# First attention: the order of Q projection, turned copies and batch work within a step

**Profiler page.** How to read it: one execution, slowest core, us unless ns; L and a number is a source line. 1 busy time by engine, 2 the same in 40 slices (tenths; PEclk the granted TensorE clock), 3 DMA queues, 4 the chain that set the end, 5 groups by cost and what they waited for, 6 DMA issues and landing times. The chain is left out here.

```text
span 2895.1 us, 46400 instructions
## 1 busy us (share of the span) xinstructions
PE 2380.9 (82%) x15766; PEld 1602.3 (55%) x15845; DVE 1905.4 (66%) x3658; ACT 1587.5 (55%) x2855; POOL 914.1 (32%) x1004
## 2 busy tenths in 40 slices
PE   1788888888888767559999966769999659999998
PEld 0566666666666644323333323335555448888887
DVE  5766767667666468458888846667777456666664
ACT  2666666666667523227777741136666344444543
POOL 2444444444444311111111111101333423544543
PEclk9999999999999977769999987879999869999999
DMA  4000000000000068233333301232222244444542
GB/s 97 15 1 16 16 1 15 16 1 8 1 1 1 12 181 249 99 131 113 97 108 100 91 23 59 73 92 73 72 77 66 64 114 135 147 152 141 152 138 61
DMA packets 178451, 217.78 MB, mean 75 GB/s; under 512 B 45343, under 2 KB 123424, under 8 KB 178240
## 3 DMA queue, kind: packets, MB, share of 16 engines
q1 hardware_dynamic: 162560, 181.16, 20.4%
q0 software_dynamic: 15680, 33.88, 4.7%
HBM read 156.16 MB, written 64.55 MB: 76 GB/s over the span
## 5 line engine op out<-in xcount | busy, mean ns | idle before, releaser
L346 POOL TENSOR_SCALAR l_row_probs<-l_row_probs,l_sums_inv 128x384 f32<-128x384 f32 (+2 forms) x384 | 369.9, 979 | 539.6 <-DVE l_sums_inv L463 539.6
L567 ACT ACTIVATE l_row_probs<-l_ps,l_minus_max 128x512 f32<-128x512 f32 (+3 forms) x512 | 262.9, 525 | 201.9 <-DVE l_minus_max L446 201.6
L1071 DVE TENSOR_REDUCE l_maxes<-l_ps 128x2 fp32r<-128x1024 f32 x256 | 311.3, 1221 | 65.7 <-PE l_ps L949 62.5
L1124 ACT ACTIVATE l_probs<-l_ps 128x1024 f32<-128x1024 f32 x256 | 258.0, 1022 | 92.2 <-PE l_ps L988 91.8
L686 PE MATMUL l_ps<-l_K,l_Q 128*128 128x256 f32 (+2 forms) x1024 | 267.9, 383 | 0.4 <-ACT l_row_probs L567 0.3
L1071 DVE TENSOR_REDUCE sa_maxes<-sa_ps 128x2 fp32r<-128x1024 f32 (+3 forms) x256 | 204.1, 821 | 80.4 <-PE sa_ps L957 80.3
L446 DVE TENSOR_REDUCE l_minus_max<-l_ps 128x1 f32<-128x512 f32 (+3 forms) x512 | 213.9, 472 | 3.2 <-PE l_ps L688 3.2
L1124 ACT ACTIVATE sa_probs<-sa_ps 128x1024 f32<-128x1024 f32 (+1 forms) x192 | 165.8, 878 | 82.8 <-PE sa_ps L997 82.8
L476 DVE SCALAR_TENSOR_TENSOR l_K<-l_ps,l_bk,l_K 64x512 fp32r<-64x512 f32 x128 | 95.0, 742 | 161.3 <-ACT l_K L582 151.7
L686 PEld LDWEIGHTS l_ps<-l_K,l_Q 128*128 128x128 f32 x1024 | 174.3, 202 | 26.3 <-issue 1.8
L702 PE MATMUL l_ps<-ident,l_row_probs 128*128 128x128 f32 x1280 | 168.3, 280 | 3.5 <-POOL l_row_probs L346 3.5
(11 more groups left out here) (368 smaller groups left out, 5852.3 us busy)
## 6 DMA issues: line engine op xcount, KB each, us to landing
ex_raw<-in_L_ffn_w_dram SPq DMA_DIRECT2D x171, 256.0 KB, 3.5
l_QS<-l_q SPq DMA_DIRECT2D x192, 64.0 KB, 2.2
l_KS<-l_k SPq DMA_DIRECT2D x192, 64.0 KB, 2.2
sa_QS<-sa_q SPq DMA_DIRECT2D x192, 64.0 KB, 2.2
l_v<-kv_V SPq DMA_DIRECT2D x8, 1024.0 KB, 4.3
l_V<-l_v SPq DMA_DIRECT2D x32, 256.0 KB, 2.5
sa_KS<-sa_k SPq DMA_DIRECT2D x192, 32.0 KB, 1.9
X<-in_x_dram SPq DMA_DIRECT2D x8, 512.0 KB, 5.1
```

Of the source, the lines that this page charges most:

```text
L346: pool.tensor_scalar(part, part, sums_inv[:, n % 2, qt:qt + 1], None, ALU.mult).then_inc(scaled, 1)
L567: act.activation(row_probs[:, n % 2, to:to + w], ps[:, at:at + w], ACT.Exp, bias=minus_max[:, n % 2, qt:qt + 1], accum_out=sums[:, n % 2, ...
L1071: dve.tensor_reduce(self.maxes[:, n % 3, slot:slot + HALF + 1:HALF], ps[:, to:to + 2 * BANK].rearrange("p (e m) -> p e m", e=2)[:, :, off: ...
L1124: act.activation(self.probs[:, n % 4, :, to:to + w], ps[:, at:at + 2 * BANK].rearrange("p (e m) -> p e m", e=2)[:, :, 0:w], ACT.Exp, scale ...
```

**Timings so far.**

| | before |
|---|---|
| time, median of 3 runs | 2897.74 us (2896.6 to 2900.05) |
| profiled execution | 2896.83 us, its span 2895.1 us |
| TensorE matmul (PE) busy | 2380.9 us, 82% |
| TensorE weight load (PEld) busy | 1602.3 us, 55% |
| VectorE (DVE) busy | 1905.4 us, 66% |
| ScalarE (ACT) busy | 1587.5 us, 55% |
| GpSimd (POOL) busy | 914.1 us, 32% |
| mean granted TensorE clock | 0.932 of full |

**Reference program.**

```python
q = jnp.einsum('bpm,hmd->bphd', fp8_round(query_input), fp8_round(W_Q)) + b_Q
k = jnp.einsum('bpm,hmd->bphd', fp8_round(key_input), fp8_round(W_K)) + b_K
v = jnp.einsum('bpm,hmd->bphd', fp8_round(value_input), fp8_round(W_V)) + b_V
scores = jnp.einsum('bqhd,bkhd->bhqk', q, k) / attn_scale
scores = jnp.where(causal[None, None], scores, jnp.float32(IGNORE))
pattern = jax.nn.softmax(scores, axis=-1)
z = jnp.einsum('bkhd,bhqk->bqhd', v, pattern)
out = jnp.einsum('bqhd,hdm->bqm', z, W_O) + b_O
```

**Change tried.** On TensorE the Q projection moves from behind the turn to directly behind the score rows, and the turn moves behind the work of place FIRST (weighing, output parts, some V units). On ScalarE and VectorE the copy of turned rows moves to the next step; on ScalarE the Q copy moves ahead of the exponentials, on VectorE the Q part directly behind the row maxima. V units, the turns of x and ctx, the root and the bias go to later steps, and two of the batch's VectorE stages are cut in two.

```diff
-        V_AT = {(6, SECOND): 0, (7, FIRST): 1, (8, SECOND): 2, (10, SECOND): 3,
-                (12, SECOND): 4, (13, FIRST): 5, (14, SECOND): 6, (15, FIRST): 7}
+        V_AT = {(7, FIRST): (1, 0), (8, SECOND): (1, 1), (10, SECOND): (1, 2), (12, SECOND): (1, 3),
+                (13, FIRST): (1, 4), (14, SECOND): (1, 5), (15, FIRST): (1, 6), (0, SECOND): (0, 7)}
...
         def turns_x(n, place):
-            return n >= 0 and n // H + 1 < B and (n % H, place) == (9, SECOND)
+            return n >= 0 and n // H + 1 < B and (n % H, place) == (11, SECOND)
         def turns_ctx(n, place):
-            return n >= 0 and n // H + 1 < B and (n % H, place) == (5, FIRST)
+            return n >= 0 and n // H + 1 < B and (n % H, place) == (6, SECOND)
...
-                    if h == 5:
+                    if h == 7:
                         root(i + 1)
-                    if 9 <= h < 9 + TT:
-                        add_bias(i + 1, h - 9)
+                    if 11 <= h < 11 + TT:
+                        add_bias(i + 1, h - 11)
...
-            stages_of_batch = (ctx_low, ctx_size, ctx_big, ctx_join, statistics, None, normalise, x_low, x_wide)
+            stages_of_batch = (ctx_low, ctx_size, ctx_big, ctx_double, ctx_join, ctx_choose, statistics, None,
+                               normalise, x_low, x_wide)
...
             for n, i, h in steps(-LEAD):
+                if is_head(n - 1):
+                    take_turned(n - 1)
                 if is_head(n + LEAD - 1) and n > -LEAD:
                     k_part(n + LEAD - 1)
                 if is_head(n + 1):
                     row_max(n + 1)
+                if is_head(n + LEAD):
+                    q_part(n + LEAD)
+                if is_head(n + 1):
                     invert_sums(n + 1, 0)
-                if is_head(n):
-                    take_turned(n)
-                if is_head(n + 1):
                     scale_last(n + 1)
                     invert_sums(n + 1, 1)
                     invert_sums(n + 1, 2)
-                if is_head(n + LEAD):
-                    q_part(n + LEAD)
...
                 if is_head(n + LEAD - 1) and n > -LEAD:
                     k_part(n + LEAD - 1)
+                if is_head(n - 1):
+                    take_turned(n - 1)
+                if is_head(n + LEAD):
+                    q_part(n + LEAD)
                 if is_head(n + 1):
                     exponent(n + 1)
-                if is_head(n + LEAD):
-                    q_part(n + LEAD)
-                if is_head(n):
-                    take_turned(n)
                 if pair_of(n) is not None:
                     take_z(pair_of(n))
...
                     score_rows(n + 1)
-                if is_head(n):
-                    turn_probs(n)
                 if is_head(n + LEAD):
                     project_q(n + LEAD)
                 for place in (FIRST, SECOND):
+                    if place == SECOND and is_head(n):
+                        turn_probs(n)
                     if place == FIRST and pair_of(n) is not None:
                         pe.wait_ge(*out_taken)
                         weigh_v(pair_of(n))
```

More of the change, by code:

```diff
@@ L281, in v_unit @@
             i, h = n // H, n % H
-            return (i + 1, V_AT[h, place]) if n >= 0 and i + 1 < B and (h, place) in V_AT else None
+            if n < 0 or (h, place) not in V_AT:
+                return None
+            ahead, u = V_AT[h, place]
+            return (i + ahead, u) if 1 <= i + ahead < B else None
         def turns_x(n, place):
-            return n >= 0 and n // H + 1 < B and (n % H, place) == (9, SECOND)
+            return n >= 0 and n // H + 1 < B and (n % H, place) == (11, SECOND)
         def turns_ctx(n, place):
-            return n >= 0 and n // H + 1 < B and (n % H, place) == (5, FIRST)
+            return n >= 0 and n // H + 1 < B and (n % H, place) == (6, SECOND)
         @block.sync
@@ L397, in ctx_big, with ctx_double @@
                 step(dve.tensor_scalar(scratch[4], scratch[2], FP8_MAX, None, ALU.is_gt))
+            def ctx_double(i):
                 step(dve.tensor_scalar(scratch[3], scratch[1], 2.0, None, ALU.mult))
@@ L404, in ctx_join, with ctx_choose @@
                 step(dve.tensor_copy(ctxb[:, :], scratch[0]))
+            def ctx_choose(i):
                 step.wait()
@@ L763, in _ @@
                         pe.wait_ge(*out_taken)
[L764 to L767, removed]
+                        j, u = v_unit(n, place)
+                        if u == 0:
+                            pe.wait_ge(ctxT_ready, j + 1)
+                        project_v(j, u)
+                        out_taken = (v_taken, 8 * j + u + 1)
                     if out_part(n, place):
```

**Effect.** The edit saved 3.1% of the run time.

The changed kernel takes 2806.77 us (median of 4 runs, 2806.12 to 2808.24), against 2897.96 us before: a ratio of 0.9686, with a 95% interval of 0.9673 to 0.9698. That is 91.2 us less. The profiled execution took 2808.24 us, its span is 2806.5 us.

What follows compares the result with a forecast made beforehand. TensorE's waits for Q and z were to bound first-attention steps: 109 us, less 20 for light steps, is 89, about 95 for 128 heads; a tenth off, 2898 - 86 = 2812 us, between 2778 and 2862.

Steps and rivals of the forecast that it cites:

- two named waits: First attention, TensorE: K projections wait 73.1 us for VectorE's Q, V units 35.8 us for ScalarE's z copy.
- 20 us for light steps: Four steps in sixteen, without weighing or output projection, keep some 0.7 us idle each as ScalarE and VectorE set the pace.
- less a tenth: A tenth taken off the gain of about 95 us for 128 heads, for waits that take the removed ones' place.
- The loop: Shared bank MISC, K projection to next: without 2.0 us of exponentials about 4.7 us, below TensorE's work in most steps.
- ScalarE reaches z sooner: V units' 35.8 us wait for z: the turned copy no longer lies in the way of ScalarE's z copy.
- "part" of the wait: V units in the first attention: the moved turn was to cover part of their wait for z.
- The rival way to slower: Exponentials, scaling, z copy and V units start 0.8 us later; 40 V units cost 32 us, 2930 us; slower had 0.08.

Runs made afterwards that it cites:

- Q order alone: The kernel before, with only the Q projection between rows and turn and both Q copies ahead of the exponentials: 2889.71 us, ratio 0.9975.

**Why the prediction was right, and where its reasons were not.**

**The cause of the outcome.** The kernel became 91.2 us faster because TensorE's recorded idle time in the first attention went from 119.6 us to 49.0 us between 140 and 900 us, while more heads passed (104 and 116, by the turns recorded there). Two moves did most of it, and without either one two thirds of the gain are gone. The Q copies ahead of the exponentials take those out of the loop of the bank that Q and K projections share; the turn between the weighing and the V unit (a projection of the next batch's V) gives TensorE work while ScalarE copies z. With the Q copies put back alone the kernel took 2870.3 us, 63.5 us more; with the turn put back alone 2866.0 us, 59.2 us more. The Q order alone, on the kernel before, brought 7.7 us, and the whole change without the Q copies 27.1 us: 7.7 and 27.1 make 35, together they make 91.

**The amount.** Forecast were 2812 us, 86 us less; measured 2806.8 us, 91.2 us less. The sum was an upper bound of 109 us of two named waits, less 20 us for light steps, scaled to 128 heads, less a tenth. Both waits went nearly to zero: between 140 and 900 us K projections waited 67.4 us for Q before and 9.0 after, V units 35.8 us for z before and 1.5 after.

**The loop.** The forecast said that the bank's loop, without the 2.0 us of exponentials, comes to about 4.7 us, less than TensorE's work in most steps. Light steps (no V weighed, no output projected), which have the least other work, went from 6.52 to 4.66 us, and with the Q copies put back to 6.54 us. This step of the argument held.

**"ScalarE reaches z sooner" was the wrong half of a reason.** With the copies moved but the turn in front of the weighing, V units still waited 26.8 us for z, although ScalarE stood idle for 40.7 us until the weighing was done. z cannot come sooner than the weighing ends; it is the turn behind it that hides the copy. The forecast credited the turn with "part" of the wait; it covers nearly all (1.5 us left).

**The rival way to slower was half real.** It said that the exponentials, behind two copies, start later and push the z copy and V units with them, at 0.8 us for each of 40 V units. They do start later: 3.46 to 4.26 us behind the K projection in the two steps looked at (507.18 to 510.64, 439.45 to 443.71), before 2.79 (514.39 to 517.18). But the V units did not pay: with the Q order alone they waited 29.5 us, less than the 35.8 us before. There another wait ate nearly all of the gain: the 67.4 us of waiting for Q turned into 62.2 us of Q projections waiting for VectorE's K part, because ScalarE copied K only after the exponentials, the turned copy and V. The forecast gave 73 us to the Q order as if it could be had by itself; only together with the rest of the change does it stand.

**The light steps.** The forecast left about 20 us of idle there for ScalarE and VectorE. After the change 30.1 us of idle stand ahead of Q projections between 140 and 900 us, for VectorE's K part, and the longest of it in the steps behind light ones: engines that got 4.66 us for a step carry their rest into the next. Mechanism right, the size low by about 10 us.

**What was not in the sum.** The granted clock. From 140 to 900 us, before, then after, then with the Q copies put back (stretch, PE and the other engines' busy us, granted clock, DMA share, GB/s):

```profile
140.00:900.00 760.00, 640.41 (x4099) 486.03 (x4162) 510.17 (x1296) 518.51 (x1263) 326.69 (x352) 0.98 0.02 7
```

```profile
140.00:900.00 760.00, 710.99 (x4573) 535.48 (x4645) 594.52 (x1439) 573.17 (x1410) 366.82 (x390) 1.00 0.02 7
```

```profile
140.00:900.00 760.00, 693.63 (x4327) 518.05 (x4326) 554.62 (x1345) 538.76 (x1308) 332.10 (x364) 0.97 0.02 7
```

Two estimates say what the clock was worth, and they do not agree well. TensorE's busy time for a head is 640.41 / 104 = 6.16 us before and 710.99 / 116.4 = 6.11 us after, for 128 heads 6 us. By the clock itself, 2% of 640 us in 104 heads are about 16 us for 128. The first is the weaker: with the Q order alone, at a mean clock of 1.00 as well, the same division gives 655.54 / 105 = 6.24 us, so it holds more than the clock. For the run with the Q copies put back, at 0.97, the second gives 3% of 694 us in 108 heads, about 25 us for 128: a good part of its 63.5 us is then not waiting but slower work behind the waits. So the forecast left out a gain of some 6 to 16 us and put the idle time of light steps some 10 us too low. The two errors point opposite ways, and that 86 came so near to 91.2 is in part luck.

**Left open.** How much of what remains belongs to the turned copies in the next step and how much to the new places of V units and batch turns was not tried apart: between the Q order alone and the whole change with the turn in front lie 23.7 us, of which the finer batch pieces would account for 6 to 10, if they are worth there what joining them cost the changed kernel. Nor was the Q projection's own move tried apart from its copies: the run with the Q order alone and the run with the Q copies put back both have it.

**What to carry to other kernels.**

A wait that the profile names can be worth all of its time and still give next to nothing (7.7 of 91 us here) when it is removed alone: look at what the engine that gets ahead will wait for next, and whether an engine that works in order (here ScalarE) can follow. In a software pipeline put the copy that frees a shared bank ahead of long work that does not need the bank, and put independent work between a product and the next use of its bank. Lengths of steps by kind, from one recurring instruction, show where a gain is paid back.

**What the runs showed of the hardware.**

TensorE's clock fell with the old order. In the kernel before, 2.60 us of idle end at 947.01 us, and right behind it the granted clock is at its lower level, 1.2 GHz:

```profile
947.01 1.04 PE L667 MATMUL l_ps<-l_ctxT,l_wk 128*128 128x512 bf16 x2 [2.60 <-DVE l_Q L469]
947.48 1.42 PE L686 MATMUL l_ps<-l_K,l_Q 128*128 128x512 f32 x2
```

```profile
947.50:949.50 2.00, 2.00 (x7) 1.72 (x6) 0.70 (x2) 0.69 (x1) 0.53 (x1) 0.50 0.00 0
```

The two score matmuls take 1.42 us there and 0.82 us at 514.63 us. Not every such wait did this (the one of 2.26 us at 528.39 us is followed by a granted clock of 1.00), and where the clock is the idle sum says little: the Q order alone had 105 us of idle at a mean clock of 1.00, the kernel with the Q copies put back 66 us at 0.97.

VectorE's rounding of ctx became slower with the new order. The same operation on 128x1024, from 140 to 1000 us before and from 140 to 900 us after (busy us, mean ns | idle before):

```profile
L174 DVE TENSOR_SCALAR l_h<-l_ctx_in 128x1024 fp8e4<-128x1024 f32 x6 | 4.1, 678 | 0.0
```

```profile
L174 DVE TENSOR_SCALAR l_h<-l_ctx_in 128x1024 fp8e4<-128x1024 f32 x6 | 5.9, 981 | 0.0
```

In both kernels it runs while GpSimd scales rows. A step before and then one after:

```profile
430.09 3.67 POOL L346 TENSOR_SCALAR l_row_probs<-l_row_probs,l_sums_inv 128x384 f32<-128x384 f32 x3 [3.65 <-DVE l_sums_inv L463]
432.37 0.68 DVE L174 TENSOR_SCALAR l_h<-l_ctx_in 128x1024 fp8e4<-128x1024 f32 x1
```

```profile
498.59 3.39 POOL L349 TENSOR_SCALAR l_row_probs<-l_row_probs,l_sums_inv 128x384 f32<-128x384 f32 x3 [2.61 <-DVE l_sums_inv L471]
499.64 0.98 DVE L174 TENSOR_SCALAR l_h<-l_ctx_in 128x1024 fp8e4<-128x1024 f32 x1
```

GpSimd's three scalings take 2.72 us in the kernel before at 504.45 us, with no rounding beside them. Beside the rounding they took 0.95 us longer before, where this operation lost nothing; after, they took 0.67 us longer and the operation 0.30 us. The meeting cost nearly the same in both steps, 0.95 and 0.97 us, and what changed is who paid.

The Trainium skill, "SBUF — State Buffer", section "Who interferes with whom", says that VectorE and GpSimd share one pair of ports, and that operations like this one can take it whole while the other waits. The trace agrees in kind, 0.30 us longer on one engine and 0.67 us on the other; that the ports are the cause was not tried apart.
